# A recommendation model's last layer: sixteen rows of 128 logits instead of four rows of 512

## The chip, the cores and the metric

The kernel runs on one core of one Trainium2 chip. The metric is the device time of one execution in microseconds (us); the time before is the median of three runs.

## What is computed

A batch of B = 2048 samples goes through a bottom network, a table lookup with pairwise products, and a top network. `bn` normalises each column over the whole batch.

```python
def _bn(x, g, b):
    m = x.mean(axis=0); v = x.var(axis=0)
    return g * (x - m) * jax.lax.rsqrt(v + EPS) + b
x = dense_inputs                                  # (2048, 13)
for W, b, g, be in bot:                           # 13 -> 512 -> 256 -> 64
    x = _bn(jax.nn.relu(x @ W + b), g, be)
embs = table rows by sparse_inputs                # (2048, 26, 64)
T = concatenate([embs, x[:, None, :]], axis=1)    # 27 vectors of 64
Z = einsum('bnd,bmd->bnm', T, T)                  # the 351 pairs above the diagonal
h = concatenate([x, Zflat], axis=1)               # (2048, 415)
for W, b, g, be in top:                           # 415 -> 512 -> 256 -> 1
    h = _bn(jax.nn.relu(h @ W + b), g, be)
return jax.nn.sigmoid(h)                          # (2048, 1)
```

The change concerns the last pass through the last loop (256 -> 1, bias, relu, mean and variance over the 2048 logits, scale and shift) and the sigmoid.

## The kernel before, in words

The order of the work is written out by hand, engine by engine, with semaphores between the engines.

- **Bottom network.** Batches lie along the free dimension in four chunks of 512 (`CHUNKS`, `CHUNK`). TensorE multiplies, ScalarE applies bias and relu on the way out of PSUM, VectorE gathers statistics and turns each normalisation into a scale of the next layer's weights and a shift of its bias. VectorE begins with constants (memsets, L816 to L821) before its first statistics (L829).
- **Gather parts.** GpSimd issues 26 indirect DMAs for each of 16 parts of 128 samples (L322 in a loop, L333 for the last part), through three buffers. Behind it TensorE transposes a part (L443), forms the pairwise products by small matmuls (L457), VectorE and ScalarE copy them into `Zs` (L256, L282), and TensorE runs layer 0 of the top network (L468, L471). The last part is written out separately (L481 to L518). Its layer 0 (L509) holds 64-column weights in two halves of the array.
- **Top layer 1.** `layer1("top")` multiplies in chunks of 512 (L395, L401); ScalarE writes `hidden1` (L584) as [128, 2, 2048], where 2 is the number of 128-row blocks of the 256 hidden values (`K1`); VectorE takes statistics (L721).
- **Top layer 2, and the end.** VectorE computes the scale of layer 1's normalisation, and `scale_w2` (L936) writes `tw2_rep`: for each of the two blocks the weight column times the scale, repeated in 32 columns. TensorE then multiplies (L556): four matmuls for each block, one for each chunk of 512 batches, each with its own group of 32 columns of the array, so chunk j fills the 32 partitions from 32 j of one PSUM bank. All 32 rows of a group are equal. Between the blocks TensorE folds the shift into a bias (L564). ScalarE adds the bias, applies relu and sums each partition (L692, on 128 partitions of 512). TensorE multiplies the sums by the constant matrix `mean_of` (L571), VectorE negates the mean (L950), ScalarE squares the differences and sums (L696), TensorE multiplies again (L574), ScalarE takes the root (L590), VectorE forms scale and shift (L954, L733 to L738, L956) while ScalarE loads the table of the sigmoid, ScalarE applies it (L701), and SyncE stores partitions 0, 32, 64 and 96 (L304).
- **Dummy matmuls.** `keep_clock(n, bank)` (L353) multiplies a zero operand n times. Sixteen stand ahead of layer 2, three behind it and ahead of L571.

The mean in the last layer is that of 32 equal rows for each chunk, hence

```python
nc.vector.memset(mean_of[:, :], 1.0 / (QUAD * B)).then_inc(consts_ready, 1)   # L821, QUAD = 32
```

Of the kernel before, what the change touches and what calls it, by code (L numbers as in the profile page):

```python
# [39 lines left out]
ACT = mybir.ActivationFunctionType  # L40

P = 128
B = 2048
# [9 lines left out]
QUAD = 32  # L53
# [14 lines left out]
ZM = NF  # L68
CHUNK = 512
CHUNKS = B // CHUNK  # L70
CU = CHUNK // UNIT
PW = NF
FIRST_COLS = slice(0, SLOTS * PW)
# [3 lines left out]
PARAMS = {}  # L77
# [2 lines left out]
        for _what in ("b", "g", "beta"):  # L80
            PARAMS[_net, _what, _layer] = (sum(w for _, w in PARAMS.values()), _w)
PARAMS["top", "W", 2] = (sum(w for _, w in PARAMS.values()), K1)
NPARAM = sum(w for _, w in PARAMS.values())


def group_pairs(g):
# [8 lines left out]
def rec_program(nc, idx, table, dense_t, params, identity, bw0, bw1, bw2, tw0x, twx, tw1, out):  # L95
    ctx = ExitStack()
    with ctx:
# [50 lines left out]
        bias2 = {"bot": sb("bias2_bot", [P, 1]), "top": sb("bias2_top", [P, 1])}  # L148
        shift_w1 = sb("shift_w1", [P, H1])
        shift_w2 = sb("shift_w2", [P, K1])  # L150
        tw2_rep = sb("tw2_rep", [P, K1, QUAD])
        ones = sb("ones", [P, P])
        idle_operand = sb("idle_operand", [P, CHUNK], mybir.dt.bfloat16)
        eps_col = sb("eps_col", [P, 1])
        mean_of = sb("mean_of", [P, P])
        logits = sb("logits", [P, CHUNK])
        logit_sum = sb("logit_sum", [P, 1])
        neg_mean = sb("neg_mean", [P, 1])
        logit_sq = sb("logit_sq", [P, CHUNK])
        sq_sum = sb("sq_sum", [P, 1])  # L160
        prob = sb("prob", [P, CHUNK])


        tr_bank = [ps("tr_bank%d" % k, [P, GROUP * P]) for k in range(2)]
# [16 lines left out]
        idx_step = sem("idx_step")  # L181
        cleared = sem("cleared")
        consts_ready = sem("consts_ready")
        slot_open = sem("slot_open")
        part_started = sem("part_started")
        landed = [[sem("landed%d_%d" % (s, g)) for g in range(GROUPS)] for s in range(SLOTS)]
# [100 lines left out]
        @block.sync  # L287
        def _(sp):

            sp.dma_start(idx_raw[:, FIRST_COLS], idx[:, FIRST_COLS]).then_inc(first_idx_loaded, 16)  # L290
            sp.dma_start(idx_raw[:, LATER_COLS], idx[:, LATER_COLS]).then_inc(idx_loaded, 16)
            sp.dma_start(dense_sb[:, :], dense_t).then_inc(bottom_loaded, 16)
            sp.dma_start(bw0_sb[:, :], bw0).then_inc(bottom_loaded, 16)
            sp.dma_start(par[:, :], params).then_inc(bottom_loaded, 16)
            sp.dma_start(w1_sb["bot"][:, :, :], bw1.rearrange("(k p) n -> p k n", p=P)).then_inc(bw1_loaded, 16)
            for dup in range(2):
                sp.dma_start(bw2_sb[:, :, dup * D:(dup + 1) * D],
                             bw2.rearrange("(k p) n -> p k n", p=P)).then_inc(bw1_loaded, 16)
            sp.dma_start(ident[:, :], identity).then_inc(ident_loaded, 16)
            sp.dma_start(tw0_sb[:, :, :], tw0x).then_inc(top_loaded, 16)  # L300
            sp.dma_start(twx_sb[:, :], twx).then_inc(top_loaded, 16)
            sp.dma_start(w1_sb["top"][:, :, :], tw1.rearrange("(k p) n -> p k n", p=P)).then_inc(top_loaded, 16)
            sp.wait_ge(prob_ready, 1)
            sp.dma_start(out, prob[0:P:QUAD, :]).then_inc(stored, 16)  # L304
            sp.wait_ge(stored, 16)


# [39 lines left out]
        def _(pe):  # L347
# [204 lines left out]
            pe.wait_ge(scaled_v["top", 1], 1)  # L552
            pe.wait_ge(relu_done["top", 1], CHUNKS * K1)
            for k in range(K1):
                for j in range(CHUNKS):
                    mm = nc.tensor.matmul(out_bank[0][QUAD * j:QUAD * (j + 1), :], tw2_rep[:, k, :],  # L556
                                          hidden1[:, k, j * CHUNK:(j + 1) * CHUNK],
                                          start=(k == 0), stop=(k == K1 - 1))
                    if (k, j) == (0, CHUNKS - 1):

                        pe.wait_ge(scaled_v["top", 1], 2)
                        pe.wait_ge(bias_ready["top", 0], 1)
                        for kb in range(K1):
                            fold = nc.tensor.matmul(small[:, 8:9], ones[:, :], shift_w2[:, kb:kb + 1],  # L564
                                                    start=(kb == 0), stop=(kb == K1 - 1))
                        fold.then_inc(fold_done["top", 1], 1)
            mm.then_inc(logits_done, 1)
            keep_clock(3, z_bank[0])

            pe.wait_ge(logit_summed, 1)  # L570
            nc.tensor.matmul(out_bank[1][:, 0:1], mean_of[:, :], logit_sum[:, :],  # L571
                             start=True, stop=True).then_inc(mean_done, 1)
# [6 lines left out]
        def _(act):  # L579
# [101 lines left out]
            for o, relu in ((0, last_relu_a), (2, last_relu_a), (1, last_relu_v), (3, last_relu_v)):  # L681
# [7 lines left out]

            act.wait_ge(logits_done, 1)  # L690
            act.wait_ge(bias_ready["top", 1], 1)
            nc.scalar.activation(logits[:, :], out_bank[0], ACT.Relu, bias=bias2["top"][:, :],  # L692
                                 accum_out=logit_sum[:, :]).then_inc(logit_summed, 1)
            act.wait_ge(logit_summed, 1)
            act.wait_ge(mean_ready, 1)
# [11 lines left out]
        def _(dve):  # L707
# [110 lines left out]
            nc.vector.memset(idle_operand[:, :], 0.0).then_inc(consts_ready, 1)  # L818
            nc.vector.memset(ones[:, :], 1.0).then_inc(consts_ready, 1)
            nc.vector.memset(eps_col[:, :], EPS).then_inc(consts_ready, 1)  # L820
            nc.vector.memset(mean_of[:, :], 1.0 / (QUAD * B)).then_inc(consts_ready, 1)  # L821
            dve.wait_ge(consts_ready, 5)


            dve.wait_ge(bottom_loaded, 48)
            for n in range(CHUNKS * K0):
                ch, o = divmod(n, K0)
                dve.wait_ge(relu_done["bot", 0], n + 1)
# [104 lines left out]

            def scale_w2():
                for k in range(K1):
                    last = nc.vector.tensor_scalar(tw2_rep[:, k, :], ones[:, 0:QUAD],  # L936
                                                   p_col("top", "W", 2)[:, k:k + 1],
                                                   norm["top", 1][:, 8, k:k + 1], ALU.mult, ALU.mult)
                last.then_inc(scaled_v["top", 1], 1)
# [68 lines left out]
```

## Time and profile before

| | us |
|---|---|
| median of three runs (lowest, highest) | 581.65 (581.29, 582.29) |
| the profiled execution | 581.63 |
| its span, first to last instruction | 579.8 |
| GpSimd busy | 395.8 (68% of the span) |
| TensorE matmuls busy | 373.9 (64%) |
| VectorE, ScalarE busy | 239.1 (41%), 189.4 (33%) |
| mean granted TensorE clock | 0.763 of full |

The span is what the engine rows cover; 1.8 us of the execution's own time lie outside it. A busy share is a mean over stages with different limits. The chain of work that ended last is followed back from the last instruction, so the stages that set the end are read from it and from the timeline.

### The profile page before, as it was taken

How to read it: one execution, taken by the hardware profiler on the slowest of the kernel's cores; microseconds unless marked ns; L12 is line 12 of the kernel's file. 1: busy time of each engine (PE TensorE's matmuls, PEld its weight loads, DVE VectorE, ACT ScalarE, POOL GpSimd, SP SyncE). 2: the span in 40 equal slices, each digit the busy share in tenths (PEclk: the TensorE clock that was granted, in tenths of full speed). 3: DMA queues.
4: the chain of work that ended last, by engine and by line, in shares of the span. 5: the costliest groups of instructions: out<-in, count | busy, mean ns of one | idle time of the engine just before them, and what ended most of it. 6: DMA issues, size and time to landing. Idle time of an engine off the chain costs nothing.

```text
span 579.8 us, 13905 instructions
## 1 busy us (share of the span) xinstructions
PE 373.9 (64%) x5827; PEld 276.7 (48%) x5827; DVE 239.1 (41%) x646; ACT 189.4 (33%) x509; POOL 395.8 (68%) x426
## 2 busy tenths in 40 slices
PE   6959769668778182745638282735638292767995
PEld 2328437466476171533626162533526171556782
DVE  5772254644644242424323242524224142455532
ACT  4742135425325050413214041413214050454223
POOL 5777777777777777777777777777777777771100
PEclk9999787798798577575858566675958566688998
DMA  8222121221212121122122121212212121220000
GB/s 236 61 27 27 26 28 28 29 29 28 30 28 28 27 29 29 28 28 28 26 28 29 28 29 26 29 25 29 29 27 29 26 29 26 29 29 9 2 0 2
DMA packets 15896, 18.31 MB, mean 32 GB/s; under 512 B 7614, under 2 KB 8894, under 8 KB 15695
## 3 DMA queue, kind: packets, MB, share of 16 engines
q0 software_dynamic: 13312, 13.66, 17.7%
q1 hardware_dynamic: 2524, 3.72, 2.0%
q8 instruction: 54, 0.88, 0.6%
q14 instruction: 6, 0.05, 0.0%
HBM read 17.34 MB, written 0.01 MB: 30 GB/s over the span
## 4 chain that ended last, share of the span: by engine, by line
POOL 66%; issue 22%; PE 7%; ACT 1%; DVE 1%; DMA 1%; POOLq 0%; DVEq 0%; ACTq 0%
POOL emb L322 63%; POOL emb L333 3%; PE l_bank L395 3%; PE l_bank L509 1%; PE l_bank L401 1%; ACT Zs L282 1%; PE z_bank L353 1%; DMA emb<-table,stage 0%; PE l_bank L556 0%; DMA idx_raw<-idx 0%; PE l_bank L506 0%; PE tr_bank L481 0%; PE l_bank L518 0%; PE tr_bank L353 0%; ACT logit_sq L696 0%
## 5 line engine op out<-in xcount | busy, mean ns | idle before, releaser
L322 POOL DMA_INDIRECT emb<-table,stage x390 | 368.9, 946 | 121.7 <-issue 118.6
L282 ACT ACTIVATE Zs<-z_bank 27x112 f32<-27x112 f32 (+3 forms) x272 | 92.2, 339 | 210.2 <-PE z_bank L457 204.4
L443 PE MATMUL tr_bank<-ident,emb 128*128 128x128 f32 x195 | 39.5, 328 | 139.4 <-DMA emb<-table,stage 119.5
L256 DVE COPY Zs<-z_bank 27x112 f32<-27x112 f32 (+3 forms) x272 | 88.7, 326 | 48.2 <-PE z_bank L457 43.0
L471 PE MATMUL l_bank<-Zs,tw_sb 128*128 128x128 f32 x840 | 105.8, 279 | 0.0
L471 PEld LDWEIGHTS l_bank<-Zs,tw_sb 128*128 128x128 f32 x840 | 101.3, 196 | 0.0
L855 DVE COPY TT<-tr_bank 128x512 f32<-128x512 f32 (+1 forms) x60 | 55.4, 972 | 108.9 <-PE tr_bank L443 108.3
L443 PEld LDWEIGHTS tr_bank<-ident,emb 128*128 128x128 f32 x195 | 25.3, 160 | 152.2 <-issue 104.5
L457 PE MATMUL z_bank<-TT 64*27 64x26 f32 x3840 | 59.7, 217 | 31.7 <-issue 20.3
L457 PEld LDWEIGHTS z_bank<-TT 64*27 64x27 f32 x3840 | 53.6, 133 | 40.0 <-issue 37.7
L866 DVE BATCH_NORM_STATS2 stats_t<-h_part 128x128 f32 x60 | 17.7, 294 | 110.4 <-ACT hidden_hi L650 110.4
L648 ACT ACTIVATE h_part<-l_bank,par 128x128 f32<-128x128 f32 x60 | 22.0, 367 | 91.1 <-PE l_bank L471 91.1
L353 PE MATMUL tr_bank<-idle_operand 128*128 128x512 bf16 x112 | 48.5, 604 | 0.0
L411 PE MATMUL l_bank<-hidden,bw_sb 13*128 13x512 f32 x32 | 27.7, 1061 | 5.4 <-DMA par<-params 5.4
L395 PE MATMUL l_bank<-hidden_hi,w_hi 128*128 128x512 f32 x64 | 26.4, 412 | 6.5 <-DVE w_hi L769 6.5
L333 POOL DMA_INDIRECT emb<-table,stage x26 | 24.6, 946 | 7.9 <-issue 7.9
L468 PE MATMUL l_bank<-x_all,twx_sb 128*128 x120 | 26.6, 305 | 4.4 <-ACT Zs L282 3.9
L468 PEld LDWEIGHTS l_bank<-x_all,twx_sb 128*128 128x128 f32 x120 | 19.5, 206 | 16.6 <-issue 16.6
L395 PE MATMUL l_bank<-hidden_lo,w_hi 128*128 128x512 f32 x64 | 25.8, 403 | 0.0
L353 PEld LDWEIGHTS tr_bank<-idle_operand 128*128 128x128 bf16 x112 | 13.7, 136 | 22.1 <-issue 20.8
L650 ACT ACTIVATE hidden_hi<-l_bank,par 128x128 f32 x60 | 21.6, 359 | 0.0
L411 PEld LDWEIGHTS l_bank<-hidden,bw_sb 13*128 13x128 f32 x32 | 10.5, 331 | 21.0 <-issue 15.1
(124 smaller groups left out, 279.4 us busy)
## 6 DMA issues: line engine op xcount, KB each, us to landing
emb<-table,stage POOLq DMA_INDIRECT x416, 2.7
tw_sb<-tw0x SPq DMA_DIRECT2D x1, 1792.0 KB, 9.2
bw_sb<-bw SPq DMA_DIRECT2D x1, 512.0 KB, 3.7
tw_sb<-tw SPq DMA_DIRECT2D x1, 512.0 KB, 11.9
twx_sb<-twx SPq DMA_DIRECT2D x1, 256.0 KB, 10.0
idx_raw<-idx SPq DMA_DIRECT2D x1, 169.0 KB, 3.1
bw_sb<-bw SPq DMA_DIRECT2D x2, 64.0 KB, 3.8
hidden<-dense_t SPq DMA_DIRECT2D x1, 104.0 KB
```

Of the source, the lines that this page charges most:

```text
L256: last = copy(dst, src[:, :, ZC * q:ZC * q + w])
L282: return nc.scalar.activation(dst, src, ACT.Copy)
L322: pool.indirect_dma_start(out=emb[:, s, k, h, :], out_offset=None, in_=table, in_offset=bass.IndirectOffsetOnAxis(ap=stage[:, s, col:col + ...
L333: pool.indirect_dma_start(out=emb_last[:, h, k, :], out_offset=None, in_=table, in_offset=bass.IndirectOffsetOnAxis(ap=stage[:, LAST_SLOT, ...
L353: nc.tensor.matmul(bank[:, :], idle_operand[:, 0:P], idle_operand[:, :], start=True, stop=True)
L395: nc.tensor.matmul(bank, w1_scaled["hi"][:, k, o * P:(o + 1) * P], hidden0[part][:, k, ch * CHUNK:(ch + 1) * CHUNK], start=(n == 0 and par ...
L411: nc.tensor.matmul(bank, bw0_sb[:, o * P:(o + 1) * P], dense_sb[:, ch * CHUNK:(ch + 1) * CHUNK], start=True, stop=True).then_inc(mm_done[" ...
L443: tr = nc.tensor.transpose(tr_bank[g % 2][:, c * P:(c + 1) * P], emb[:, s, k, :, :].rearrange("p h d -> p (h d)"), ident[:, :])
L457: mm = nc.tensor.matmul(bank[QUAD * j:QUAD * j + V, x * ZM:(x + 1) * ZM], one, one[:, 1:V], start=True, stop=True)
L468: nc.tensor.matmul(acc, twx_sb[:, cols], x_all[:, bass.ds(i * (2 * UNIT), 2 * UNIT)], start=True, stop=False)
L471: mm = nc.tensor.matmul(acc, tw0_sb[:, c, cols], Zs[:, c, :], start=False, stop=(c == ZC - 1))
L855: nc.vector.tensor_copy(TT[:, 0, :, n0:n0 + w].rearrange("p b n -> p n b"), tr_bank[g % 2][:, 0:w * UNIT].rearrange("p (n b) -> p n b", n= ...
```

## The change

Logits are laid out as sixteen rows of 128 batches. Partition group q (32 partitions, `QUAD`) still holds chunk q of 512 batches, but the chunk is cut into `LB` = 4 blocks of 128, and block j goes to partition 8 j of the group (`LROW` = 8). It does so by weights of 32 columns in which one column, the one numbered 8 j, holds the weights and the other 31 are zero; four such matmuls, one for each block, accumulate into the same 32 x 128 area of PSUM. So 16 of the 128 partitions hold logits, and the other 112 hold the sum of zeros. `mean_of` now has 1/B in the sixteen rows that count and zero elsewhere; it is made on VectorE from `ones` and a new column of the parameters.

```diff
+LB = CHUNK // P
+LROW = QUAD // LB
...
-NPARAM = sum(w for _, w in PARAMS.values())
+NPARAM = sum(w for _, w in PARAMS.values()) + 1
...
-        tw2_rep = sb("tw2_rep", [P, K1, QUAD])
+        tw2_col = sb("tw2_col", [P, K1, LB * QUAD])
...
-        logits = sb("logits", [P, CHUNK])
+        logits = sb("logits", [P, P])
...
-            sp.dma_start(out, prob[0:P:QUAD, :]).then_inc(stored, 16)
+            sp.dma_start(out.rearrange("q (j b) -> (q j) b", j=LB), prob[0:P:LROW, :]).then_inc(stored, 16)
...
             for k in range(K1):
-                for j in range(CHUNKS):
-                    mm = nc.tensor.matmul(out_bank[0][QUAD * j:QUAD * (j + 1), :], tw2_rep[:, k, :],
-                                          hidden1[:, k, j * CHUNK:(j + 1) * CHUNK],
-                                          start=(k == 0), stop=(k == K1 - 1))
-                    if (k, j) == (0, CHUNKS - 1):
...
+                for j in range(LB):
+                    for q in range(NQ):
+                        first = (q * LB + j) * P
+                        mm = nc.tensor.matmul(out_bank[0][QUAD * q:QUAD * (q + 1), 0:P],
+                                              tw2_col[:, k, j * QUAD:(j + 1) * QUAD], hidden1[:, k, first:first + P],
+                                              start=(k == 0 and j == 0), stop=(k == K1 - 1 and j == LB - 1))
+                if k == 0:
...
             keep_clock(3, z_bank[0])
 
+            pe.wait_ge(mean_of_ready, 1)
             pe.wait_ge(logit_summed, 1)
...
-            nc.scalar.activation(logits[:, :], out_bank[0], ACT.Relu, bias=bias2["top"][:, :],
+            nc.scalar.activation(logits[:, :], out_bank[0][:, 0:P], ACT.Relu, bias=bias2["top"][:, :],
...
-            nc.vector.memset(mean_of[:, :], 1.0 / (QUAD * B)).then_inc(consts_ready, 1)
+            nc.vector.memset(tw2_col[:, :, :], 0.0).then_inc(consts_ready, 1)
...
             dve.wait_ge(bottom_loaded, 48)
+            nc.vector.tensor_scalar_mul(mean_of[:, :], ones[:, :], par[:, NPARAM - 1:NPARAM]).then_inc(mean_of_ready, 1)
...
-                    last = nc.vector.tensor_scalar(tw2_rep[:, k, :], ones[:, 0:QUAD],
+                    last = nc.vector.tensor_scalar(tw2_col[:, k, 0:LB * QUAD:QUAD + LROW], ones[:, 0:LB],
...
+    params[0:P:LROW, NPARAM - 1] = 1.0 / B
```

`logit_sq` and `prob` shrink from [128, 512] to [128, 128] with `logits`.

On TensorE, from the dummy matmuls ahead of layer 2 to the second mean, the kernel before has (tw_rep is `tw2_rep`, l_bank here `out_bank`):

```order
L353 MATMUL z_bank<-idle_operand 128x512 x16
L556 MATMUL l_bank<-hidden,tw_rep 32x512 x4
L564 MATMUL tr_bank<-shift_w,ones 128x1 x2
L556 MATMUL l_bank<-hidden,tw_rep 32x512 x4
L353 MATMUL z_bank<-idle_operand 128x512 x3
L571 MATMUL l_bank<-logit_sum,mean_of 128x1
L574 MATMUL l_bank<-sq_sum,mean_of 128x1
```

and the changed kernel, in the same place:

```order
L356 MATMUL z_bank<-idle_operand 128x512 x16
L561 MATMUL l_bank<-hidden,tw_col 32x128 x16
L569 MATMUL tr_bank<-shift_w,ones 128x1 x2
L561 MATMUL l_bank<-hidden,tw_col 32x128 x16
L356 MATMUL z_bank<-idle_operand 128x512 x3
L577 MATMUL l_bank<-logit_sum,mean_of 128x1
L580 MATMUL l_bank<-sq_sum,mean_of 128x1
```

Four matmuls of 512 columns became sixteen of 128, twice; nothing else moved on TensorE.

On VectorE, among the constants at the start, the changed kernel has:

```order
L824 MEMSET idle_operand 128x256
L825 MEMSET ones 128x128
L826 MEMSET eps_col 128x1
L827 MEMSET tw_col 128x256
L832 TENSOR_SCALAR mean_of<-ones,par 128x128
L836 BN_STATS stats_b<-z_bank 128x6
```

The memset of `tw2_col` stands where that of `mean_of` stood, and the making of `mean_of` stands as one more instruction ahead of the first statistics.

## Rows read from the trace of the kernel before

**Rows 1.** The page: chain that ended last, by engine; costliest group of instructions.
```profile
POOL 66%; issue 22%; PE 7%; ACT 1%; DVE 1%; DMA 1%; POOLq 0%; DVEq 0%; ACTq 0%
...
L322 POOL DMA_INDIRECT emb<-table,stage x390 | 368.9, 946 | 121.7 <-issue 118.6
```

**Rows 2.** The timeline of GpSimd, its last gather (start us, us).
```profile
523.44 0.94 POOL L333 DMA_INDIRECT emb<-table,stage  x1 [0.30 <-issue]
```

**Rows 3.** The timeline of the last 11 us (start us, us, instruction, [idle before]).
```profile
569.21 0.51 DVE L936 TENSOR_SCALAR tw_rep<-ones,par,norm_top 128x32 f32<-128x32 f32 x2
...
569.77 1.06 PE L556 MATMUL l_bank<-hidden,tw_rep 128*32 128x512 f32 x8 [0.25 <-DVE tw_rep L936]
...
571.30 1.07 PE L556 MATMUL l_bank<-hidden,tw_rep 128*32 128x512 f32 x8
...
572.30 0.82 PE L353 MATMUL z_bank<-idle_operand 128*128 128x512 bf16 x3
572.43 0.69 ACT L692 ACTIVATE logits<-l_bank,bias_top 128x512 f32<-128x512 f32 x1 [4.19 <-PE l_bank L556]
573.02 0.19 ACT L692 ACTIVATION_READ_ACCUMULATOR logits<-l_bank,bias_top 128x1 f32 x1
...
573.26 0.38 PE L571 MATMUL l_bank<-logit_sum,mean_of 128*128 128x1 f32 x2
...
573.94 0.72 ACT L696 ACTIVATE logit_sq<-logits,neg_mean 128x512 f32<-128x512 f32 x1 [0.73 <-DVE neg_mean L950]
...
574.80 0.38 PE L574 MATMUL l_bank<-sq_sum,mean_of 128*128 128x1 f32 x2 [1.16 <-ACT logit_sq L696]
...
575.50 1.28 ACT L701 ACT_TABLE_LOAD   x1
...
576.51 0.27 DVE L956 TENSOR_SCALAR norm_top<-neg_mean,norm_top,par 128x1 f32<-128x1 f32 x1
576.82 0.81 ACT L701 ACTIVATE prob<-logits,norm_top 128x512 f32<-128x512 f32 x1
577.65 0.61 SPq L304 DMA_DIRECT2D out<-prob  x1
```

**Rows 4.** The timeline of TensorE at the last part: column groups sharing the array.
```profile
525.92 1.09 PE L509 MATMUL l_bank<-tw_sb,Zs 128*64 128x128 f32 x16
...
528.38 1.29 PE L495 MATMUL z_bank<-TT 64*27 64x26 f32 x128 [0.42 <-DVE TT L269]
```

**Rows 5.** Weight loads of two lines: count, then min/median/max ns.
```profile
L556 PEld LDWEIGHTS l_bank<-hidden,tw_rep x16: 105/108/110, 569.8 to 571.3; 128*32 128x32 f32 x16
...
L509 PEld LDWEIGHTS l_bank<-tw_sb,Zs x112: 132/138/232, 522.1 to 539.0; 128*64 128x64 f32 x112
```

**Rows 6.** Stretches: us, busy by engine, PEclk, DMA share, GB/s.
```profile
525.90:529.60 3.70, 3.27 (x150) 2.48 (x150) 1.88 (x7) 1.61 (x5) 0.00 (x0) 1.00 0.00 0
569.70:572.30 2.60, 2.53 (x21) 0.84 (x21) 0.56 (x5) 0.00 (x0) 0.00 (x0) 1.00 0.02 6
```

**Rows 7.** The page: ScalarE from PSUM at 128 elements (busy us, mean ns).
```profile
L648 ACT ACTIVATE h_part<-l_bank,par 128x128 f32<-128x128 f32 x60 | 22.0, 367 | 91.1 <-PE l_bank L471 91.1
```

**Rows 8.** ScalarE from SBUF at 128 and 2048 elements: min/median/max ns.
```profile
L683 ACT ACTIVATE hidden_hi<-h_part x4: 293/301/310, 538.9 to 540.9; 128x128 fp32r<-128x128 f32 x4
...
L627 ACT ACTIVATE x_all<-x_all,norm_bot x1: 2095/2095/2095, 81.4 to 81.4; 128x2048 f32<-128x2048 f32 x1
```

**Rows 9.** The timeline of VectorE before its first work on data.
```profile
6.93 0.27 DVE L818 MEMSET idle_operand<- 128x256 uint32 x1
...
10.22 0.70 DVE L829 BATCH_NORM_STATS2 stats_b<-z_bank 128x6 f32<-128x512 f32 x1 [2.73 <-ACT z_bank L616]
```

**Rows 10.** The timeline of TensorE in one gather part.
```profile
299.92 2.09 PE L457 MATMUL z_bank<-TT 64*27 64x26 f32 x133 [0.59 <-DVE TT L855]
303.38 0.82 PE L457 MATMUL z_bank<-TT 64*27 64x26 f32 x52 [1.37 <-issue]
```

**Rows 11.** DMA queues from 570 to 573 us: packets, MB, share of 16 engines.
```profile
q8 instruction: 1, 0.02, 2.0%
```

More of the change, by code:

```diff
@@ L155, in rec_program @@
         mean_of = sb("mean_of", [P, P])
-        logits = sb("logits", [P, CHUNK])
+        logits = sb("logits", [P, P])
         logit_sum = sb("logit_sum", [P, 1])
         neg_mean = sb("neg_mean", [P, 1])
-        logit_sq = sb("logit_sq", [P, CHUNK])
+        logit_sq = sb("logit_sq", [P, P])
         sq_sum = sb("sq_sum", [P, 1])
-        prob = sb("prob", [P, CHUNK])
+        prob = sb("prob", [P, P])
         tr_bank = [ps("tr_bank%d" % k, [P, GROUP * P]) for k in range(2)]
@@ L183, in rec_program @@
         consts_ready = sem("consts_ready")
+        mean_of_ready = sem("mean_of_ready")
         slot_open = sem("slot_open")
@@ L554, in _ @@
             for k in range(K1):
-                for j in range(CHUNKS):
-                    mm = nc.tensor.matmul(out_bank[0][QUAD * j:QUAD * (j + 1), :], tw2_rep[:, k, :],
-                                          hidden1[:, k, j * CHUNK:(j + 1) * CHUNK],
-                                          start=(k == 0), stop=(k == K1 - 1))
-                    if (k, j) == (0, CHUNKS - 1):
[L561 to L566, printed above, removed]
+                for j in range(LB):
[5 more added lines that the diff above has]
+                if k == 0:
+                    pe.wait_ge(scaled_v["top", 1], 2)
+                    pe.wait_ge(bias_ready["top", 0], 1)
+                    for kb in range(K1):
+                        fold = nc.tensor.matmul(small[:, 8:9], ones[:, :], shift_w2[:, kb:kb + 1],
+                                                start=(kb == 0), stop=(kb == K1 - 1))
+                    fold.then_inc(fold_done["top", 1], 1)
             mm.then_inc(logits_done, 1)
             keep_clock(3, z_bank[0])
+            pe.wait_ge(mean_of_ready, 1)
             pe.wait_ge(logit_summed, 1)
```

## The prediction

> **What bounds the kernel now.** I read the chain of waits first. Two thirds of the chain are GpSimd, and the issue time beside it belongs mostly to GpSimd as well: its gathers follow each other with 0.30 us between them, 390 in the loop at 0.946 us with 118.6 us of issue [rows 1]. The last one starts at 523.44 us and ends at 524.39 us [rows 2]. What the change does before that moves the end only if it holds up a gather. After that the kernel is a serial tail of 55 us. The change works in its last ten. There the timeline shows one engine at a time: VectorE scales the weights, TensorE multiplies twice eight records, ScalarE evicts and sums, TensorE forms the mean, ScalarE squares and sums, TensorE again, then VectorE's chain beside ScalarE's table load, the sigmoid, the store [rows 3]. Each step starts within 0.1 us of the end of the one before it, or after an equally short VectorE or ScalarE step that is not among the rows. So what a step here loses, the end gains, unless something that ran beside it becomes the later one.
>
> **The change part by part.** The sum is made against the profiled execution, 581.63 us for a span of 579.8; the median of the runs shown is 581.65, so I move both by the same amount.
>
> *Scaling the weights.* Two instructions of 128x32 took 0.51 us together [rows 3]. Now each writes 4 elements. The nearest small row with two scalars is L956, 0.27 us for one element, against about 0.30 for one of L936 [rows 3]. I take 0.025 us off each: -0.05. Ends: 0 and -0.06.
>
> *Layer 2 on TensorE.* Before: 4 matmuls for each of two blocks, 8 records, 1.06 and 1.07 us [rows 3]. Four groups of 32 columns run side by side, so a block streams two records of 512 columns one after another. Now a group streams eight records of 128 columns, the same number of columns, but with eight weight loads where there were two. The nearest row is L509: 128 rows deep, 128 columns streamed, accumulating, groups of 64 columns side by side: 16 records, eight for each group, 1.09 us [rows 4]. I add 0.01 for two more groups that start a few ns later: 1.10 us. Twice that is 2.20 against 2.13: +0.07, and I take +0.08, as the fold between the blocks follows the stream. The lower end is 0. Can four groups be fed fast enough? A block has 32 records in 0.85 us, 27 ns for each; L495 issued 128 records, four column groups too, in 1.29 us, 10 ns for each [rows 4]. The upper end is a loss of overlap: each of the 48 added loads at the 108 ns that a 32-column load lasts [rows 5] standing alone is 5.2 us. I take the near end, since L509's 16 loads of 138 ns would by themselves be 2.2 us [rows 5] and the whole group took 1.09. Both stretches have the granted clock at 1.00, its level of 2.4 GHz [rows 6].
>
> The Trainium skill speaks against this edit here: in "TensorE: Matmul & The Clock Gate", under "The mechanism" of its part on packing small matmuls, weight loads overlap matmuls in flight only where they use different row groups. All loads of this layer use all the rows. By that rule the sum would be the first rival's below; by the rows of L509, whose loads use all rows too, it is the one above. The trace disagrees with the rule as far as L509 goes.
>
> *Three ScalarE instructions.* L692, L696 and L701 go from 512 to 128 elements a partition. From PSUM, relu with bias at 128 takes 0.367 us (L648) [rows 7] against 0.69 for L692 [rows 3]: -0.32. From SBUF, scale and bias at 2048 took 2.095 us (L627) [rows 8] against 0.81 for the sigmoid at 512 [rows 3]: 1.283 us over 1536 elements, 0.835 ns each, which is 0.32 us for 384. I take -0.32 three times, -0.96. One end: the copy from SBUF at 128 takes 0.301 (L683) [rows 8], and square and sigmoid at that duration would give -0.42 and -0.51, -1.25 in all. The other: a part that does not shrink with the accumulation, -0.75. The two readings of the accumulator (0.19 us) stay. The sigmoid's table load (575.50, 1.28 us) and VectorE's chain (ending 576.51 + 0.27) both end at 576.78 [rows 3]; both start after the root, both move with it, and neither hides any of the gain.
>
> *The mean matmul and the three dummies.* They stand ahead of L571 in TensorE's order. They cost nothing now: they start at 572.30 and their records end at 573.12, and L571 starts at 573.26, when ScalarE has the sum [rows 3]. With ScalarE 0.32 us earlier L571 would start at 572.94, counted without the shift that both share. Three records of 0.38 us in 0.82 us start 0.22 apart, so the third leaves the array at about 572.30 + 3 x 0.22 = 572.96. I take +0.02. Ends: 0, and +0.18 if L571 waits for the whole recorded end. The new wait on `mean_of` has been over since the start. Behind it stand L571 and L574, for which VectorE and ScalarE wait; its price is 0 to 0.05 (the waiting instruction passes while the dummies run).
>
> *The store.* 8 KB in 16 rows of 512 B instead of 4 of 2048 B. From its issue at 577.65 to the end of the span are 2.15 us [rows 3]; latency, not bytes. I take 0, ends -0.1 and +0.3.
>
> *The start.* On VectorE a memset of 128x256 (0.27 us, as L818) and one 128x128 product with a scalar (L936 takes 0.30 for 32 elements; it could take 1 us here and cost nothing) replace a memset of 0.17. The statistics start at 10.22 after 2.73 us of idle [rows 9], which covers it. Without that cover it would still lie in the bottom network, which has GpSimd's first three parts of gathers (78 x 1.25 us) to hide in. One more column of parameters, 512 B in all: 0.
>
> Sum: -0.05 + 0.08 - 0.96 + 0.02 = -0.91 us. Profiled execution 580.72; median **580.75**, 0.16% less.
>
> **The rivals.**
>
> *Weight loads that hold the array (slower).* The place is L561 of the changed kernel. If each of the 48 added loads stands alone, +5.2 - 0.91 = +4.3 us: 586.0. It decides from the point where 9 of the 48 are exposed (0.97 us). For it: nothing here loads four groups of 128-row weights in such quick change. Against it: L509 and L495 [rows 4]. Chance 0.04.
>
> *TensorE waits for its own instructions.* The change adds 96 instructions in a burst. In a gather part L457 stopped after 133 records for 1.37 us with nothing to wait for but issue, in the middle of a run of small matmuls [rows 10]. If layer 2 did that: -0.91 + 1.37 = +0.46: 582.1, below what can be told from no change. Against: a layer has 64 records in all, L495 ran 128 without a stop [rows 4], and in the three microseconds around the layer there is a single packet of instructions [rows 11]. Chance 0.04.
>
> *The dummies hold the mean.* +0.16 more, 580.9. For: L571 now comes due while the third is in the array. Against: a released matmul normally follows the stream and not the recorded end, as records overlap within each group of rows 3. Chance 0.12.
>
> *More than the sum.* Square and sigmoid shrink like the copy (-0.29 more), or the shorter rows of the store land 0.1 sooner: down to 580.4. The scatter of runs, 1.0 us between the lowest and highest of three, acts the same way. Chance 0.28.
>
> *It does nothing.* The fixed part of the three instructions carries them and the layout costs what it saves: 581.6. Against: L648 at 128 beside L692 at 512 [rows 3, 7]. Chance 0.04.
>
> **How the numbers follow.** The forecast has the remaining 0.48. A measurement of this kernel can tell about 0.2% from no change, 1.16 us, so a gain of 0.91 falls short of it. Faster by more than that: the case with more than the sum, 0.28. Slower: the first rival, 0.04. Within: forecast, fetch, dummies and nothing, 0.68. Range: the low ends of the terms (-0.06, 0, -1.25, 0, -0.1) give -1.41, 580.2, and with a little scatter 580.0. The high ends without loss of overlap (0, +0.2, -0.75, +0.18, +0.3) come near 0, and I cut at 581.7, which leaves out the loads, the fetch and little more.
>
> **What would show it.** Right: L692, L696 and L701 at 0.37, 0.40 and 0.49 us; each block of layer 2 within 1.03 to 1.15 us; the mean matmul right behind the third dummy; the span from the first of layer 2 to the issue of the store at 7.0 us, from 7.88 (577.65 less 569.77); gathers ending where they did. Wrong: a block of layer 2 over 1.3 us, or a gap in it; ScalarE above 0.45 us for the first two; a store that takes over 2.3 us; or a difference of more than 0.5 us that arises before 565 us, where this change has no work on the path.

## The result, and the profile after

| | before | changed |
|---|---|---|
| median of 22 runs each, us | 581.57 | 580.41 |
| lowest, highest | 580.46, 583.44 | 579.75, 581.28 |
| profiled execution, span | 581.63, 579.8 | 580.18, 578.4 |

The ratio is 0.9979 with a 95% interval of 0.9973 to 0.9986: a gain of 1.2 us (0.8 to 1.6). The forecast was 580.75, 0.91 us less than before, in a range of 580.0 to 581.7. The measured time lies in the range, and 0.91 lies within the interval of the gain.

The page of the changed kernel: its span, the chain that ended last by engine, and the costliest group. They answer to [rows 1].

```profile
span 578.4 us, 13981 instructions
...
POOL 66%; issue 22%; PE 7%; ACT 1%; DVE 1%; DMA 1%; POOLq 0%; DVEq 0%; ACTq 0%
...
L325 POOL DMA_INDIRECT emb<-table,stage x390 | 368.8, 946 | 121.7 <-issue 118.6
```

The gathers are as they were. The last one starts at 523.21 us, 0.23 earlier than in [rows 2]; in the fourteen traces of this document it starts at 523.21 to 524.26 us, so 0.23 is within what such traces differ by.

```profile
523.21 0.94 POOL L336 DMA_INDIRECT emb<-table,stage  x1 [0.30 <-issue]
```

At ScalarE's last relu of layer 1 the two traces are 0.53 us apart (and at the relu ahead of it as well, 563.34 and 562.81). The row of the kernel before, then that of the changed one:

```profile
566.09 0.69 ACT L584 ACTIVATE hidden<-l_bank,bias_top 128x512 f32<-128x512 f32 x1 [2.06 <-PE l_bank L401]
```

```profile
565.56 0.69 ACT L590 ACTIVATE hidden<-l_bank,bias_top 128x512 f32<-128x512 f32 x1 [2.06 <-PE l_bank L404]
```

This distance stays the same up to the scaling of layer 2's weights (569.21 and 568.68 us). The last relu of layer 1 starts at 565.56 to 567.17 us in the eleven traces of kernels that have the change's edits at the start, mean 566.20, and at 565.71 to 566.41 us in the three without, mean 566.07. So the 0.53 us are scatter between executions as far as these traces can tell; the 22 executions of the kernel before alone spread over 3.0 us.

The timeline of the last 10 us of the changed kernel (start us, us, instruction, idle before), which answers to [rows 3]. L943 is the scaling of layer 2's weights, L561 layer 2, L356 the dummy matmuls, L698 relu and sum, L577 and L580 the mean matmuls, L702 the square, L707 table load and sigmoid, L963 the last coefficient, L307 the store.

```profile
568.68 0.48 DVE L943 TENSOR_SCALAR tw_col<-ones,par,norm_top 128x4 f32<-128x4 f32 x2
...
569.22 1.08 PE L561 MATMUL l_bank<-hidden,tw_col 128*32 128x128 f32 x32 [0.23 <-DVE tw_col L943]
...
570.76 1.08 PE L561 MATMUL l_bank<-hidden,tw_col 128*32 128x128 f32 x32
...
571.91 0.37 ACT L698 ACTIVATE logits<-l_bank,bias_top 128x128 f32<-128x128 f32 x1 [4.19 <-PE l_bank L561]
572.00 0.59 PE L356 MATMUL z_bank<-idle_operand 128*128 128x512 bf16 x2 [0.16 <-issue]
572.18 0.19 ACT L698 ACTIVATION_READ_ACCUMULATOR logits<-l_bank,bias_top 128x1 f32 x1
...
572.48 0.30 PEld L577 LDWEIGHTS l_bank<-logit_sum,mean_of 128*128 128x128 f32 x2 [0.38 <-issue]
572.51 0.35 PE L577 MATMUL l_bank<-logit_sum,mean_of 128*128 128x1 f32 x2
...
573.16 0.40 ACT L702 ACTIVATE logit_sq<-logits,neg_mean 128x128 f32<-128x128 f32 x1 [0.79 <-DVE neg_mean L957]
...
573.71 0.38 PE L580 MATMUL l_bank<-sq_sum,mean_of 128*128 128x1 f32 x2 [0.84 <-ACT logit_sq L702]
...
574.40 1.28 ACT L707 ACT_TABLE_LOAD   x1
...
575.41 0.27 DVE L963 TENSOR_SCALAR norm_top<-neg_mean,norm_top,par 128x1 f32<-128x1 f32 x1
575.71 0.49 ACT L707 ACTIVATE prob<-logits,norm_top 128x128 f32<-128x128 f32 x1
576.23 0.57 SPq L307 DMA_DIRECT2D out<-prob  x1
```

To compare two traces whose earlier parts differ by chance, I count the tail from VectorE's start on layer 2's weights to the issue of the store: 577.65 - 569.21 = 8.44 us before, 576.23 - 568.68 = 7.55 us now. The difference is 0.89. Step by step:

| stretch | before | changed | difference | forecast |
|---|---|---|---|---|
| scaling starts to layer 2 starts | 0.56 | 0.54 | -0.02 | -0.05 |
| layer 2 starts to relu starts | 2.66 | 2.69 | +0.03 | +0.08 |
| relu to VectorE's negation | 1.25 | 1.00 | -0.25 | -0.30 |
| negation to second mean matmul, with the square | 1.12 | 0.80 | -0.32 | -0.32 |
| second mean matmul to sigmoid | 2.02 | 2.00 | -0.02 | 0 |
| sigmoid to the store's issue | 0.83 | 0.52 | -0.31 | -0.32 |

A block of layer 2 takes 1.08 us in 32 records, where eight took 1.06. The three ScalarE instructions take 0.37, 0.40 and 0.49 us. The one step that gave less than its share is the third: 0.07 us of relu's 0.32 are missing, and the weight load of the first mean matmul stands 0.11 us behind the end of ScalarE's sum (572.48 after 572.37), where 0.05 stood before (573.26 after 573.21):

```profile
573.26 0.30 PEld L571 LDWEIGHTS l_bank<-logit_sum,mean_of 128*128 128x128 f32 x2 [0.64 <-ACT logits L692]
```

### The profile page after: what moved, and what is told of

The parts are those of the page before. It is cut to its first block, busy times and chain, and to the rows that moved or that the text cites. A ratio compares the mean times of both kernels' runs of the same rounds, so it can differ in the third digit from the quotient of the medians.

```text
span 578.4 us, 13981 instructions
## 1 busy us (share of the span) xinstructions
PE 370.1 (64%) x5853; PEld 280.9 (49%) x5875; DVE 239.9 (41%) x647; ACT 188.7 (33%) x509; POOL 395.6 (68%) x426
## 4 chain that ended last, share of the span: by engine, by line
POOL 66%; issue 22%; PE 7%; ACT 1%; DVE 1%; DMA 1%; POOLq 0%; DVEq 0%; ACTq 0%
POOL emb L325 63%; POOL emb L336 3%; PE l_bank L398 3%; PE l_bank L404 1%; PE l_bank L512 1%; ACT Zs L285 1%; PE z_bank L356 1%; DMA emb<-table,stage 0%; PE l_bank L561 0%; DMA idx_raw<-idx 0%; PE l_bank L509 0%; PE tr_bank L484 0%; PE l_bank L521 0%; PE z_bank L498 0%; DVE stats_t L727 0%
## 5 line engine op out<-in xcount | busy, mean ns | idle before, releaser
L474 PE MATMUL l_bank<-Zs,tw_sb 128*128 128x128 f32 x840 | 107.7, 282 | 0.0
L474 PEld LDWEIGHTS l_bank<-Zs,tw_sb 128*128 128x128 f32 x840 | 103.4, 200 | 0.0
L356 PE MATMUL tr_bank<-idle_operand 128*128 128x512 bf16 x95 | 41.9, 607 | 5.4 <-issue 5.4
L356 PEld LDWEIGHTS tr_bank<-idle_operand 128*128 128x128 bf16 x112 | 13.7, 136 | 22.4 <-issue 21.1
```

Source lines behind the costliest of these rows:

```text
L356: nc.tensor.matmul(bank[:, :], idle_operand[:, 0:P], idle_operand[:, :], start=True, stop=True)
L474: mm = nc.tensor.matmul(acc, tw0_sb[:, c, cols], Zs[:, c, :], start=False, stop=(c == ZC - 1))
```

## The experiments

Kernels with 8 or more executions have a ratio to the kernel before on the same chip, with its 95% interval. The tail is given for all, always as defined above, from one profiled execution each; kernels whose tails should be equal differ by 0.01 us at most (e2 and e9, e3 and e5, e4 and the change). The expectations quoted here count it to the end of the span instead, which adds the 2.1 to 2.2 us of the store (1.8 in e8_blocks16).

| kernel | tail, us | ratio (interval) |
|---|---|---|
| before | 8.44 | |
| changed | 7.55 | 0.9979 (0.9973 to 0.9986) |
| e1_scalar_only | 8.82 | 1.0006 (0.9997 to 1.0016) |
| e12_scalar_only_2 | 7.48 | 0.9984 (0.9975 to 0.9994) |
| e2_tensor_only | 8.51 | 0.9999 (0.9990 to 1.0008) |
| e9_start_only | 8.51 | 0.9998 (0.9989 to 1.0007) |
| e3_wait_early | 7.48 | |
| e4_two_dummies | 7.55 | |
| e5_wait_early_two | 7.49 | |
| e6_blocks64 | 7.43 | 0.9975 (0.9965 to 0.9986) |
| e7_blocks32 | 9.54 | |
| e8_blocks16 | 18.15 | |
| e11_one_fold | 7.33 | |
| e10_best | 7.16 | 0.9971 (0.9961 to 0.9982) |

### One half at a time: e1_scalar_only, e12_scalar_only_2, e2_tensor_only

Theory: the whole gain is that three ScalarE instructions became shorter, and the new layout costs TensorE next to nothing. The first experiment narrows the three instructions in the kernel before.

```diff
-            nc.scalar.activation(logits[:, :], out_bank[0], ACT.Relu, bias=bias2["top"][:, :],
+            nc.scalar.activation(logits[:, 0:P], out_bank[0][:, 0:P], ACT.Relu, bias=bias2["top"][:, :],
...
+            act.wait_ge(consts_ready, 6)
             act.wait_ge(coef_ready["top", 2], 1)
-            nc.scalar.activation(prob[:, :], logits[:, :], ACT.Sigmoid,
+            nc.scalar.activation(prob[:, 0:P], logits[:, 0:P], ACT.Sigmoid,
```

The square is narrowed likewise, and a memset of `prob` (`consts_ready` 6) fills what is not written.

> The kernel before, with the three ScalarE instructions of the end (relu, square, sigmoid) narrowed to the first 128 of the 512 columns; layer 2 on TensorE stays four matmuls of 512. It leaves three quarters of the logits out of the mean, the variance and the sigmoid (the rest of the output is zero). Let the tail be the time from VectorE's start on layer 2's weights to the end of the span: 10.59 us before, 9.68 after the change. Theory (the gain is these three instructions): tail 9.6 to 9.7, each 0.32 us shorter, whole kernel -0.9 to -1.0 us. Rival (a good part of the measured 0.2% comes from elsewhere, from the start or from TensorE): tail over 9.9, or a whole kernel less than 0.5 us faster.

The tail did not shrink, it grew to 8.82, and the whole kernel stayed where it was. The timeline of its end:

```profile
574.21 0.26 ACT L590 ACTIVATE norm_top<-l_bank,eps_col 128x1 f32<-128x1 f32 x1 [0.47 <-PE l_bank L574]
...
575.49 0.27 DVE L958 TENSOR_SCALAR norm_top<-neg_mean,norm_top,par 128x1 f32<-128x1 f32 x1
575.84 1.28 ACT L702 ACT_TABLE_LOAD   x1 [1.37 <-DVE norm_top L958]
577.13 0.49 ACT L702 ACTIVATE prob<-logits,norm_top 128x128 f32<-128x128 f32 x1
577.65 0.61 SPq L304 DMA_DIRECT2D out<-prob  x1
```

The root of the kernel before:

```profile
575.23 0.26 ACT L590 ACTIVATE norm_top<-l_bank,eps_col 128x1 f32<-128x1 f32 x1 [0.47 <-PE l_bank L574]
```

There the table load began right after the root, at 575.50, and ran beside VectorE's chain [rows 3]. Here it begins at 575.84, after the last coefficient (575.49 + 0.27), and the sigmoid waits for it: from root to sigmoid 2.92 us (577.13 - 574.21), where it was 1.59 before (576.82 - 575.23). That is 1.33 us, which ate the 0.96 and 0.37 more. The only thing that differs between root and sigmoid is my own edit, a second wait ahead of the sigmoid: with it the load went behind the wait for the last coefficient. So I ran it again with that wait at ScalarE's start.

```diff
+            act.wait_ge(consts_ready, 6)
             act.wait_ge(bottom_loaded, 48)
...
-            act.wait_ge(consts_ready, 6)
             act.wait_ge(coef_ready["top", 2], 1)
```

> e1_scalar_only again without its flaw: there a second wait ahead of the sigmoid stood between the root and the sigmoid, and ScalarE's table load came after VectorE's last coefficient (575.84) instead of beside its chain. Here that wait stands at ScalarE's start, nothing else differs. It leaves the same three quarters of the logits out. Theory (the gain is the three narrowed instructions, and e1 lost it to the table load): table load right after the root, tail 9.6 to 9.7 against 10.59 before and 10.97 in e1, whole kernel -0.8 to -1.0 us. Rival (narrowing gives nothing without the new layout): whole kernel within 0.3 us of before again, tail over 10.3.

```profile
574.91 0.26 ACT L590 ACTIVATE norm_top<-l_bank,eps_col 128x1 f32<-128x1 f32 x1 [0.47 <-PE l_bank L574]
575.19 1.28 ACT L702 ACT_TABLE_LOAD   x1
...
576.20 0.27 DVE L958 TENSOR_SCALAR norm_top<-neg_mean,norm_top,par 128x1 f32<-128x1 f32 x1
576.51 0.49 ACT L702 ACTIVATE prob<-logits,norm_top 128x128 f32<-128x128 f32 x1
577.02 0.61 SPq L304 DMA_DIRECT2D out<-prob  x1
```

The load is back behind the root (575.19), the sigmoid starts 1.60 us after the start of the root (576.51 - 574.91), and the tail is 7.48, 0.96 less than before: three times 0.32. The ratio says -0.9 us (-1.5 to -0.3). The rival that narrowing gives nothing without the layout falls, and so it is shown that it was the place of the added wait that cost e1_scalar_only its gain. What the layout does is that the narrowed instructions still cover all logits. The other half, the changed kernel with 512 columns on ScalarE:

```diff
-            nc.scalar.activation(logits[:, :], out_bank[0][:, 0:P], ACT.Relu, bias=bias2["top"][:, :],
+            nc.scalar.activation(logits[:, :], out_bank[0], ACT.Relu, bias=bias2["top"][:, :],
```

`logits`, `logit_sq` and `prob` have 512 columns again, and the store takes the first 128 of them.

> The changed kernel, but the three ScalarE instructions run over 512 columns again; the 384 columns behind the logits are whatever layer 1 left in the bank, and they go into mean and variance. The one-column weights, the sixteen matmuls, the zeroed weight tile, the mean matrix and the 16-row store stay. Theory: all of that costs 0 to +0.1 us: tail 10.55 to 10.70, whole kernel within 0.2% of before. Rival (the other edits carry part of the gain): tail under 10.4 or whole kernel faster by 0.3 us or more. Rival (weight loads hold the array): tail 13 or more.

```profile
568.78 0.48 DVE L943 TENSOR_SCALAR tw_col<-ones,par,norm_top 128x4 f32<-128x4 f32 x2
...
572.01 0.69 ACT L698 ACTIVATE logits<-l_bank,bias_top 128x512 f32<-128x512 f32 x1 [4.19 <-PE l_bank L561]
...
573.32 0.16 DVE L957 TENSOR_SCALAR neg_mean<-l_bank 128x1 f32<-128x1 f32 x1 [2.20 <-PE l_bank L577]
...
577.29 0.57 SPq L307 DMA_DIRECT2D out<-prob  x1
```

The tail is 8.51, +0.07, and the ratio is 1 within its interval. The two halves add up: -0.96 and +0.07 make the -0.89 of the change. The negation starts 1.31 us after relu here, against 1.25 before, so 0.06 of the 0.07 lie at the mean matmul. Layer 2 gives +0.04 (from its start, 569.31, to relu 2.70 us against 2.66), which the shorter scaling (-0.03) nearly takes back.

### The start: e9_start_only

The whole-kernel gain (1.2 us) is 0.3 larger than the tail's. This kernel is the one before with only those edits of the change that lie outside layer 2 and ScalarE: the constants at the start, the parameter column and the wait ahead of the mean matmul.

```diff
+        tw2_col = sb("tw2_col", [P, K1, P])
...
+            pe.wait_ge(mean_of_ready, 1)
             pe.wait_ge(logit_summed, 1)
...
-            nc.vector.memset(mean_of[:, :], 1.0 / (QUAD * B)).then_inc(consts_ready, 1)
+            nc.vector.memset(tw2_col[:, :, :], 0.0).then_inc(consts_ready, 1)
...
+            nc.vector.tensor_scalar_mul(mean_of[:, :], ones[:, :], par[:, NPARAM - 1:NPARAM]).then_inc(mean_of_ready, 1)
```

> The kernel before with the edits that are not in layer 2: a memset of a 128x256 tile in the place of that of the mean matrix, the mean matrix made on VectorE from a parameter column, the added wait ahead of the mean matmul. Layer 2 and ScalarE stay as before. Theory: whole kernel within 0.1% of before, tail 10.59 to 10.66 (the wait is over long before). Rival (the 0.25 us by which the measured gain exceeds the tail's comes from the start): whole kernel 0.2 to 0.4 us faster.

Ratio 0.9998 (0.9989 to 1.0007), tail 8.51, again with 1.31 us from relu to the negation. No gain of the start shows, but the interval, -0.6 to +0.4 us, is too wide to exclude 0.3. The tail's 0.89 lies within the interval of the change's own gain (0.8 to 1.6), so the 0.3 may be nothing but scatter; no run here settles it.

### What holds the mean matmul: e3_wait_early, e4_two_dummies, e5_wait_early_two

```diff
+            pe.wait_ge(mean_of_ready, 1)
             pe.wait_ge(bias_ready["bot", 0], 1)
...
-            pe.wait_ge(mean_of_ready, 1)
             pe.wait_ge(logit_summed, 1)
```

> The changed kernel with TensorE's wait for the mean matrix moved from the mean matmul to the bottom network, so that the mean matmul waits for the sum alone. In the changed kernel the mean matmul's weight load started 0.11 us after ScalarE had written the sum (572.48 after 572.37), in the kernel before 0.05 us (573.26 after 573.21). Theory A (the second wait costs a step of its own): 0.05 to 0.06 now. Theory B (the third dummy matmul is still in the array): the load may start earlier, but the matmul stays where it was, and the time from ScalarE's start on relu to VectorE's negation stays at 1.00 us; by theory A it is 0.93 to 0.95.

The other edit is `keep_clock(2, z_bank[0])` for `keep_clock(3, z_bank[0])`.

> The changed kernel with two dummy matmuls behind layer 2 instead of three. Theory B (the third dummy holds the mean matmul): the time from ScalarE's start on relu to VectorE's negation falls from 1.00 to 0.93 to 0.95 us. Theory A (the second wait): it stays within 0.02 of 1.00. Neither expects the granted clock to fall before the second mean matmul.

The timelines, e3_wait_early first: the reading of the sum, the mean matmul's weight load, VectorE's negation.

```profile
572.73 0.19 ACT L698 ACTIVATION_READ_ACCUMULATOR logits<-l_bank,bias_top 128x1 f32 x1
572.98 0.30 PEld L577 LDWEIGHTS l_bank<-logit_sum,mean_of 128*128 128x128 f32 x2 [0.32 <-ACT logits L698]
...
573.40 0.16 DVE L957 TENSOR_SCALAR neg_mean<-l_bank 128x1 f32<-128x1 f32 x1 [1.81 <-PE l_bank L577]
```

```profile
573.07 0.19 ACT L698 ACTIVATION_READ_ACCUMULATOR logits<-l_bank,bias_top 128x1 f32 x1
573.38 0.30 PEld L577 LDWEIGHTS l_bank<-logit_sum,mean_of 128*128 128x128 f32 x2 [0.60 <-issue]
...
573.80 0.16 DVE L957 TENSOR_SCALAR neg_mean<-l_bank 128x1 f32<-128x1 f32 x1 [1.88 <-PE l_bank L577]
```

With the wait moved, the load starts 0.06 us after the sum (572.98 after 572.92) and the negation 0.93 us after relu; with a dummy fewer, 0.12 and 1.00, as in the changed kernel. Theory A holds, theory B falls: it is the second wait ahead of the mean matmul that costs 0.07 us, though its semaphore was reached 564 us earlier (`mean_of` is written by 8.06 us in the changed kernel). The third dummy costs nothing.

> The changed kernel with both: the wait for the mean matrix moved to the bottom network, and two dummy matmuls instead of three. If either of the two alone frees the mean matmul, this shows nothing more than the better of them; if each holds it in turn (the wait 0.05 us, the dummy to 572.44 in the changed kernel's trace), only both together give 0.93 to 0.95 us from ScalarE's start on relu to VectorE's negation, against 1.00.

It gave 0.93 us and a tail of 7.49: no more than the moved wait alone.

### How fine the blocks may be: e6_blocks64, e7_blocks32, e8_blocks16

The same layout with 8, 16 and 32 blocks for each chunk, so 32, 64 and 128 rows of 64, 32 and 16 logits.

```diff
-LB = CHUNK // P
+LB = 8
+LW = CHUNK // LB
...
-                                              tw2_col[:, k, j * QUAD:(j + 1) * QUAD], hidden1[:, k, first:first + P],
+                                              tw2_col[:, k, j * QUAD:(j + 1) * QUAD], hidden1[:, k, first:first + LW],
```

> The change carried one step further: 32 rows of 64 logits, twice 32 matmuls of 64 columns. Theory (weight loads of the other column groups run beside the stream, and the stream decides as long as a record may take 10 ns or more): a block is 64 records in four groups, 14 ns each by the stream, so 1.05 to 1.15 us, as with 128; the three ScalarE instructions lose 0.05 us each; tail 9.5 to 9.6 against 9.68, whole kernel 1.0 to 1.1 us faster than before, or 0.15 more than the change. Rival (weight loads hold the array once the streams are short): a block over 1.5 us, tail over 10.3, the gain gone.

```profile
570.06 1.10 PE L562 MATMUL l_bank<-hidden,tw_col 128*32 128x64 f32 x64 [0.23 <-DVE tw_col L944]
...
572.79 0.31 ACT L699 ACTIVATE logits<-l_bank,bias_top 128x64 f32<-128x64 f32 x1 [4.24 <-PE l_bank L562]
...
576.95 0.54 SPq L308 DMA_DIRECT2D out<-prob  x1
```

A block took 1.10 us and relu 0.31; the tail is 7.43, 0.12 less than the change, 0.15 had been expected. The ratio, 0.9975, cannot be told from the change's.

> 64 rows of 32 logits: a block is 128 records. Theory: by the stream a record would have 7 ns, and the last part's small products took 10 ns for each of 128, so the issue decides now: a block 1.25 to 1.35 us, ScalarE 0.08 us less for each of three than at 128, tail 9.7 to 10.0. Rival (loads of 32 columns, 108 ns each, no longer hidden): a block of several us.

```profile
569.58 1.30 PE L562 MATMUL l_bank<-hidden,tw_col 128*32 128x32 f32 x128 [0.25 <-DVE tw_col L944]
570.80 0.61 PE L570 MATMUL tr_bank<-shift_w,ones 128*128 128x1 f32 x4
571.34 0.33 PE L562 MATMUL l_bank<-hidden,tw_col 128*32 128x32 f32 x15
573.26 1.17 PE L562 MATMUL l_bank<-hidden,tw_col 128*32 128x32 f32 x113 [1.60 <-issue]
```

The first block took 1.30 us for 128 records, as expected. But then TensorE stopped for 1.60 us with nothing to wait for but issue, after 15 records of the second block, and the tail is 9.54, where 7.6 to 7.9 had been expected (9.7 to 10.0 less the store). This stop had not been expected of this run.

> All 128 rows, 16 logits each: a block is 256 records. Theory: issue at 9 to 10 ns for each, 2.3 to 2.7 us a block, against 1.08; ScalarE 0.09 us less for each of three than at 128; tail 12 to 13 us. If TensorE also stops to fetch instructions, as it did for 1.37 us among the pairwise products, there is a gap of 1 to 2 us in one block and the tail is 13 to 15.

```profile
569.64 1.42 PE L562 MATMUL l_bank<-hidden,tw_col 128*32 128x16 f32 x147 [0.27 <-DVE tw_col L944]
573.16 1.11 PE L562 MATMUL l_bank<-hidden,tw_col 128*32 128x16 f32 x109 [2.10 <-issue]
...
575.05 0.41 PE L562 MATMUL l_bank<-hidden,tw_col 128*32 128x16 f32 x15
576.75 1.91 PE L562 MATMUL l_bank<-hidden,tw_col 128*32 128x16 f32 x128 [1.29 <-issue]
580.49 1.73 PE L562 MATMUL l_bank<-hidden,tw_col 128*32 128x16 f32 x113 [1.84 <-issue]
```

Three stops, 2.10, 1.29 and 1.84 us. In both kernels the first comes after 147 records of layer 2 and its fold (128 + 4 + 15, and 147). In e8_blocks16 the next two follow 128 and 128 records later (109 + 4 + 15, then 128). Each record is a weight load and a matmul, so 128 records are 256 instructions. The queue that brings instructions moved four packets between 569 and 584 us (packets, MB, share of 16 engines):

```profile
q8 instruction: 4, 0.07, 1.9%
```

In the same stretch there were two in e7_blocks32, and one each in e6_blocks64 and in the changed kernel. The layer with its fold has 516, 260, 132 and 68 records in them, so about one packet for 128 records where there are that many. That the stops are waits for instructions is inferred from these counts and from the absence of any other releaser; no run took them away.

The granted clock fell in e8_blocks16 as well; the stretches give us, busy time by engine, clock, DMA share and GB/s:

```profile
569.00:573.00 4.00, 1.79 (x149) 1.34 (x148) 0.92 (x6) 0.00 (x0) 0.00 (x0) 1.00 0.01 4
...
577.00:580.00 3.00, 1.66 (x125) 1.55 (x116) 0.00 (x0) 0.00 (x0) 0.00 (x0) 0.50 0.03 5
```

The clock was still at 1.00 (2.4 GHz) through the first stop, 2.10 us without TensorE work, and at 0.50 (1.2 GHz) by 577 us. The last records were slower with it, 1.91 us for 128, where 109 had taken 1.11 us before, and the tail of 18.15 us was longer than the 10 to 13 expected (12 to 15 less the store). The Trainium skill, "Runtime: NRT & Kernel Launch", section "Instruction fetch mechanics", says that instructions are fetched in blocks of 16 KiB, 256 instructions, the next one while the current one runs, mostly hidden. The spacing of the stops agrees; "mostly hidden" does not hold in e7_blocks32 and e8_blocks16, where 256 instructions went in 1.3 us and the stops took 1.29 to 2.10 us.

The changed kernel has 68 records from the start of layer 2 to its end (32 + 4 + 32), e6_blocks64 has 132. Both ran without a stop. By this count the step to 64 columns was 15 records short of the stop, and the step to 32 was over it.

### A version that beats both: e11_one_fold, e10_best

In the changed kernel the fold between the blocks holds TensorE for 0.53 us, from its start at 570.23 to the next block's at 570.76. Adding the two halves of the shift on VectorE first leaves one matmul.

```diff
-                    for kb in range(K1):
-                        fold = nc.tensor.matmul(small[:, 8:9], ones[:, :], shift_w2[:, kb:kb + 1],
-                                                start=(kb == 0), stop=(kb == K1 - 1))
+                    fold = nc.tensor.matmul(small[:, 8:9], ones[:, :], shift_sum[:, :], start=True, stop=True)
...
-                                    ALU.mult).then_inc(scaled_v["top", 1], 1)
+                                    ALU.mult).then_inc(coef_ready["top", 1], 1)
+            dve.wait_ge(coef_ready["top", 1], 2)
+            nc.vector.tensor_tensor(shift_sum[:, :], shift_w2[:, 0:1], shift_w2[:, 1:2],
+                                    ALU.add).then_inc(scaled_v["top", 1], 1)
```

> The changed kernel with the shift of the two halves added on VectorE first, so that the fold between the blocks is one matmul (2 records) instead of two (4). The fold holds TensorE for 0.53 us between the blocks in the changed kernel (570.23 to 570.76). Theory: 0.30 to 0.33 us, tail 9.4 to 9.5 against 9.68. Rival (VectorE's added step comes too late): the fold starts later and gives the gain back. VectorE's product ends 0.6 us before the fold starts, so this is not expected.

The fold takes 0.32 us and the tail is 7.33, 0.22 less than the change. e10_best joins this to 64-column blocks, the moved wait and two dummies.

> A version meant to beat both: 32 rows of 64 logits, one fold matmul, the early wait and two dummy matmuls. Each part as measured or expected by itself: -0.15, -0.22, -0.07. Tail 9.2 to 9.35 against 9.68, whole kernel 1.3 to 1.4 us faster than before (0.23%). Rival (the parts give each other back, or the clock falls for want of dummies): tail over 9.5.

```profile
571.12 0.38 PE L571 MATMUL tr_bank<-shift_sum,ones 128*128 128x1 f32 x2
...
571.43 1.10 PE L564 MATMUL l_bank<-hidden,tw_col 128*32 128x64 f32 x64
...
576.70 0.55 SPq L309 DMA_DIRECT2D out<-prob  x1
```

Tail 7.16, 0.39 less than the change and 1.28 less than before; ratio 0.9971 (0.9961 to 0.9982), a gain of 1.7 us (1.0 to 2.3). It is faster than the kernel before. That it is faster than the change is seen in the tail alone, in one execution of each; the intervals of the two ratios overlap.

## Why the prediction was right

- *What bounds the kernel.* Right: gathers and chain are unchanged, and 0.89 us of the difference lie in the last ten microseconds, as forecast. The start showed no gain in e9_start_only (-0.6 to +0.4 us).
- *A sign of being wrong that came.* More than 0.5 us before 565 us was to count against the prediction, and the two traces are 0.53 apart there. The sign was set too tight: traces of kernels that differ up to that point by no more than a memset, the making of `mean_of` or a wait start the last relu at 565.56 to 567.17 us. The tail, where the change works, is counted without it.
- *Three ScalarE instructions, -0.96.* Right to 0.01 us: 0.32 for each (0.37, 0.40, 0.49 as forecast), and e12_scalar_only_2 shows -0.96 with nothing else changed in the tail. To carry the price per element of L648 and L627 over to the square and the sigmoid was the choice that mattered; the other end, with the copy's duration, did not come (0.40 and 0.49 against 0.30).
- *The table load hides nothing.* Right (load and VectorE's chain both end at 575.68), and more fragile than I said: in e1_scalar_only one added wait pushed it behind VectorE's chain and cost 1.33 us, more than the whole change gives.
- *Layer 2, +0.08.* Slightly too dear: +0.02 for each block, +0.03 for the whole stretch. The 64 weight loads ran beside the stream of the four column groups, as in L509, the row it was taken from. The rule of the Trainium skill ("TensorE: Matmul & The Clock Gate", "The mechanism"), that weight loads overlap only matmuls of other row groups, would have made the block about 3.5 us long, an estimate from 32 loads of 0.11 us each; the trace has them within the 1.08 us of a block, all of them on all rows.
- *Scaling, -0.05.* Measured -0.02 to -0.03: two instructions of 4 elements took 0.48 us where two of 32 took 0.51.
- *The mean matmul, +0.02 for the dummies and 0 to 0.05 for the wait.* The term was mis-sized and put on the wrong cause. It cost 0.07 us, by the second wait. I had called that wait over since the start and passed while the dummies run, priced it at 0 to 0.05 us without a row, and left it out of the sum. The third dummy itself costs nothing (e4_two_dummies). The rival "the dummies hold the mean" falls with it.
- *Instruction fetch.* The rival did not happen at 128 columns, and the stop of e7_blocks32 makes it a real one, 79 records away by the count above.
- *More than the sum.* The median moved by 1.16 us and the ratio by 1.2, the tail by 0.9. No step gave more than 0.05 us over its forecast: square and sigmoid did not shrink like the copy. What is over, 0.3 us, is less than half the interval and stays open.
- *How near the sum came.* The tail gave 0.89 for a sum of 0.91. The three ScalarE terms carry that. Among the small ones there is luck: scaling and the mean matmul cost 0.03 and 0.05 more than forecast, and layer 2 cost 0.05 less.
- *What could be told from no change.* I had set 1.16 us and put a gain of 0.91 below it. Over 22 executions of each kernel the interval is 0.8 wide and leaves out zero, so a gain of 0.91 would have been told.

## What to carry to other kernels

In a serial tail, the partitions that a result leaves empty are time: each elementwise instruction over 512 elements that was laid over four times as many rows gave 0.32 us on ScalarE, and the matmul stream, with four column groups side by side, paid 0.02 us a block for it. Before going finer, count the records of the burst: a stop for instructions cost 1.3 to 2.1 us here, more than the 0.96 us that three such instructions gave. And look at what hangs on each wait that is added: a table load that was hidden came out, and a second wait ahead of one instruction cost 0.07 us though it had long been met.

## What the runs showed of the hardware that I had not expected

- A wait on a semaphore that had been reached long before cost TensorE 0.06 to 0.07 us where it was the second ahead of the mean matmul, in e2, e4, e9 and the change (1.31 or 1.00 us from relu to the negation, against 1.25 before and 0.93 in e3 and e5, where it stood elsewhere).
- A second wait ahead of the sigmoid put its table load (1.28 us) behind the wait for the last coefficient, 1.33 us later than it could have been used (e1_scalar_only against e12_scalar_only_2).
- Bursts of short matmuls stopped for what looks like their own instructions, in code that is written out, without a loop on the chip: for 1.60 us in e7_blocks32, which issues 128 records in 1.30 us, and for 2.10, 1.29 and 1.84 us in e8_blocks16, where the clock then fell to 0.50.
